# Layer L1 of a graph stack on one core: softplus polynomial as squared factors, and the seams between scan halves, merge and next pass rewritten

## The edit

The degree 9 polynomial becomes u times four factors (square + constant), each square (scaled and shifted u) made by ScalarE into a dead tile, each multiplication on VectorE. In the edge pass TensorE spreads the running maximum before the unit's sum matmuls, and VectorE reads it after the one-hot and the collection of the slot instead of before. In the scan the loop over the two rounds of half 0 is unrolled; the copy of the finished sum and the clearing move into the next half's first step, behind the decay (ScalarE) and the edge slots (TensorE), and the loads of the gate's inputs are issued after the second step's loads. In the merge the 49 gathers are issued one per turn of the lanes, the barrier behind the weight loads is replaced by a wait in the first pair of blocks, and the index computation of the next pass is moved ahead of the merge.

```diff
@@ -57,8 +57,11 @@
 PART = HS // 4
 RING = 16
 
-LOG1P = (0.9999999698794722, -0.49999493139350404, 0.3331909678405794, -0.24842982026917387, 0.19106006030265443,
-         -0.13663244241678296, 0.07822593357169284, -0.029505227536289626, 0.005232691459110232)
+LOG1P_SCALE = 0.5186097065375468
+LOG1P_FACTORS = ((-1.2040492250976962, 0.11629843217324451),
+                 (-0.7388818261791252, 0.7267470587927436),
+                 (-0.04265660315539486, 0.8761158620806742),
+                 (0.5234627122785834, 0.29748214478348434))
 
 
 NOT_POOL = (ENG.Activation, ENG.PE, ENG.DVE, ENG.SP)
@@ -1104,14 +1107,14 @@
                         self.find_highest(i, g)
                     elif j == 2:
                         self.run_highest(i, g)
-                    else:
-                        self.negate_top(i, g)
                 if j == 1:
                     self.behind(self.keep_factor, 1, i, g, edge, self.GROUPS)
                 self.behind(self.one_hot, self.WEIGH, i, v, edge)
                 if j == 0 and edge != "last":
                     self.leaky(i, g)
                 self.behind(self.collect, self.COLLECT, i, v, edge)
+                if j == 3 and edge != "last":
+                    self.negate_top(i, g)
 
             def act_slot(self, i, v, edge=None):
                 g, j = v // self.Q, v % self.Q
@@ -1124,12 +1127,11 @@
 
             def pe_slot(self, i, v, edge=None):
                 g, j = v // self.Q, v % self.Q
+                if j == 2 and edge != "last":
+                    self.spread_top(i, g)
                 self.behind(self.sum_rows, self.SUM, i, v, edge)
-                if edge != "last":
-                    if j == 1:
-                        self.turn_highest(i, g)
-                    elif j == 2:
-                        self.spread_top(i, g)
+                if j == 1 and edge != "last":
+                    self.turn_highest(i, g)
 
             def begin(self):
                 self.gather_all()
@@ -1774,6 +1776,8 @@
             ws = lsb("ws1", [P, 2, 2 * H])
             sc1 = lsb("score_at1", [P, T, H])
             low = lsb("low", [P, H])
+            shifts = lsb("shifts", [P, len(LOG1P_FACTORS)])
+            chain.apart(*[(dve, lambda n=n, v=v: dve.memset(shifts[:, n:n + 1], v)) for n, (v, _) in enumerate(LOG1P_FACTORS)])
             chain.step(dve, lambda: dve.memset(low[:, :], -BIG))
             chain.dma(sp, ld, *[lambda k=k, v=v: sp.dma_start(att[:, k, :], v.rearrange("h d -> (h d)").partition_broadcast(P))
                                 for k, v in enumerate((a["L1_gnn_gat_a_src"], a["L1_gnn_gat_a_tgt"]))])
@@ -1924,9 +1928,10 @@
                     yield ch.step(act, lambda: act.activation(u, d_, ACT.Abs))
                     yield ch.step(act, lambda: act.activation(u, u, ACT.Exp, scale=-1.0),
                                   lambda: act.activation(d_, d_, ACT.Relu))
-                    yield ch.step(dve, lambda: dve.tensor_scalar(dx, u, LOG1P[-1], None, ALU.mult))
-                    for n in LOG1P[-2::-1]:
-                        yield ch.step(dve, lambda: dve.scalar_tensor_tensor(dx, dx, n, u, ALU.add, ALU.mult))
+                    square = xin[:, k, :, 0:HS]
+                    for n, (_, rest) in enumerate(LOG1P_FACTORS):
+                        yield ch.step(act, lambda: act.activation(square, u, ACT.Square, scale=LOG1P_SCALE, bias=shifts[:, n:n + 1]))
+                        yield ch.step(dve, lambda: dve.scalar_tensor_tensor(dx, square, rest, dx if n else u, ALU.add, ALU.mult))
                     yield ch.step(dve, lambda: dve.tensor_tensor(d_, dx, d_, ALU.add))
                     yield ch.step(dve, lambda: dve.tensor_tensor(dx, d_, xc[:, k, :, :], ALU.mult))
                     now, g, z = slice(h * HS, (h + 1) * HS), h // 2, h % 2
@@ -2015,7 +2020,6 @@
             chain.step(dve, lambda: dve.tensor_scalar(al[:, :, :], al[:, :, :], -1.0, None, ALU.mult))
             chain.apart(*[(dve, lambda c=c: dve.tensor_scalar(diag[:, c, :], ident[:, :], dp[:, c:c + 1], None, ALU.mult))
                           for c in range(2)])
-            act.sem_inc(s_copied, 1)
             act.sem_inc(s_turned, 1)
             dve.sem_inc(s_gated, 2)
             pe.sem_inc(s_o, 1)
@@ -2081,7 +2085,7 @@
             def load_gate(half, g, c):
 
                 back = g * TS if c == 0 else g * TS + TS
-                sp.wait_ge(s_copied, half + 1)
+                sp.wait_ge(s_whole, half + 1)
                 sp.dma_start(x_s[:, :], by_time["xc"][:, c, ds(g * TS, TS)]).then_inc(s_x, 16)
                 sp.wait_ge(s_gated, 2 * half + 2)
                 sp.dma_start(z_s[:, :], gate_rows[:, 1 - c, ds(back, TS)]).then_inc(s_z, 16)
@@ -2115,6 +2119,16 @@
                 row = g * TS + w * (4 * ROW) + n // 2 * (2 * ROW)
                 sp.wait_ge(s_turned, e + n // 2 + 2)
                 sp.dma_start(sorted_y[ds(row, 2 * ROW), :].rearrange("(b p) d -> p b d", p=ROW), o_s[:, :, :]).then_inc(s_kept, 16)
+
+            def copy_sum(half):
+                act.wait_ge(s_whole, half + 1)
+                act.wait_ge(s_gated, 2 * half + 2)
+                act.activation(y_sb[:, :].rearrange("p (k n) -> p k n", n=HS), y_ps[:, :, 0:HS], ACT.Copy).then_inc(s_copied, 1)
+
+            def clear_sum(half):
+                pe.wait_ge(s_copied, half + 1)
+                for z in range(2):
+                    pe.matmul(y_ps[:, z, 0:HS], zeros[:, 0:P], zeros[:, 0:HS], start=True, stop=False, skip_group_check=True)
 
             def scan_round(g, f, turn, c, w):
 
@@ -2128,6 +2142,8 @@
                     edges.sp_slot(i, v)
                     edges.sp_slot(i, v + 1)
                     load_bc(STEPS * r + k + 2, k % 2)
+                    if w == 0 and k == 1:
+                        load_gate(half, g, c)
                     if k == 0:
                         dve.wait_ge(s_dt[f], 32 * (turn + 1))
                         act.wait_ge(s_dt[f], 32 * (turn + 1))
@@ -2139,11 +2155,15 @@
                     if k == 3:
                         gate(g, half, w, (2 * f + c - 1) % 4)
                     make_decay(r, k, m, 2 * f + c)
+                    if w == 0 and k == 0:
+                        copy_sum(half)
                     edges.act_slot(i, v)
                     edges.act_slot(i, v + 1)
                     keep_state(r, k, m)
                     edges.pe_slot(i, v)
                     edges.pe_slot(i, v + 1)
+                    if w == 0 and k == 0:
+                        clear_sum(half)
                     add_up(r, k)
                     if c and k % 2 == 0:
                         if k == 0:
@@ -2156,24 +2176,13 @@
             def scan_half(g, f, turn, c):
 
                 half = 2 * g + c
-                load_gate(half, g, c)
-                pe.wait_ge(s_copied, half + 1)
-                for z in range(2):
-                    pe.matmul(y_ps[:, z, 0:HS], zeros[:, 0:P], zeros[:, 0:HS], start=True, stop=False, skip_group_check=True)
-                if c == 0:
-                    with nc.Fori(0, MR // 2, engines=NOT_POOL) as w:
-                        scan_round(g, f, turn, c, w)
-                else:
-                    for w in range(MR // 2):
-                        scan_round(g, f, turn, c, w)
+                for w in range(MR // 2):
+                    scan_round(g, f, turn, c, w)
                 pe.wait_ge(s_x, 16 * (half + 1))
                 for z in range(2):
                     mm = pe.matmul(y_ps[:, z, 0:HS], diag[:, c, :], x_s[:, z * HS:(z + 1) * HS], start=False, stop=False,
                                    skip_group_check=True)
                 mm.then_inc(s_whole, 1)
-                act.wait_ge(s_whole, half + 1)
-                act.wait_ge(s_gated, 2 * half + 4)
-                act.activation(y_sb[:, :].rearrange("p (k n) -> p k n", n=HS), y_ps[:, :, 0:HS], ACT.Copy).then_inc(s_copied, 1)
 
             def scan_group(g, f, turn, more):
 
@@ -2186,6 +2195,9 @@
             for b in range(2):
                 load_bc(b, b, True)
             load_dt(0, 0)
+            for z in range(2):
+                mm = pe.matmul(y_ps[:, z, 0:HS], zeros[:, 0:P], zeros[:, 0:HS], start=True, stop=True)
+            mm.then_inc(s_whole, 1)
             edges.begin()
             with nc.Fori(0, NG // 2, engines=NOT_POOL) as pair:
                 for f in range(2):
@@ -2197,6 +2209,7 @@
             sp.wait_ge(s_gated, 4 * NG + 2)
             sp.dma_start(z_s[:, :], gate_rows[:, 1, NP:NP + TS]).then_inc(s_z, 16)
             pe.wait_ge(s_gated, 4 * NG + 4)
+            copy_sum(2 * NG)
             for w in range(2):
                 gate(NG, 2 * NG, w, 1)
             for w in range(2):
@@ -2219,21 +2232,21 @@
...
-        merge_loaded = sem("merge_loaded")
+        weights_here = sem("weights_here")
...
+        all_loaded = 16 * (len(names) + len(sides) + 5)
 
 
         with ExitStack() as local:
@@ -2241,20 +2254,24 @@
             y_all = lsb("y_all", [P, T, D])
             PART_OF = 10
```

(43 more changed lines are left out.)

## The program it belongs to

```python
e = leaky_relu(s_src[src] + s_tgt[tgt], 0.2); exp_e = exp(e - max(e))
attn = exp_e / (segment_sum(exp_e, tgt)[tgt] + 1e-16)
agg = segment_sum(proj[src] * attn[:, :, None], tgt)
h_local = layer_norm(elu(agg + x + gat_b))

# _mamba(x[perm])
xc, z = split(xs @ in_proj_w.T); xc = silu(conv4(xc) + conv_b)
dt = softplus(dbc[:, :16] @ dt_proj_w.T + dt_proj_b)
dA = exp(dt[:, :, None] * A); dBx = (dt * xc)[:, :, None] * Bm[:, None, :]
h = dA_t * h + dBx_t; y_t = h @ C_t            # scan over t, 16 states
y = (y + xc * D_param) * silu(z) @ out_proj_w.T

h_attn = layer_norm(x + y[inv])
gate = sigmoid(h_local @ wl.T + h_attn @ wg.T)
h = gate * h_local + (1 - gate) * h_attn
out = layer_norm(h + relu(h @ ff1_w.T + ff1_b) @ ff2_w.T + ff2_b)
```

## The kernel as it stood

| | before |
|---|---|
| median of 3 runs, us | 8077.06 (8076.39 to 8082.29) |
| profiled execution: time / span, us | 8047.32 / 8045.5 |
| mean granted TensorE clock | 0.86 |
| busy, whole span: PE, DVE, ACT, POOL | 67%, 65%, 40%, 57% |
| preparation, 3036 to 3340 us, 3250 to 3300: DVE, ACT busy in 50 us | 39.89, 29.60 us |
| scan with edge pass | first scan 3408.8, last 4921.4 us |
| merge's gathers | 4969.4 to 5030.0 us |
| first gather of the next pass | 5558.5 us, after 15.1 us in which GpSimd stood idle |
| one ScalarE pass over 128x896 in the preparation (its Relu, L1926) | 0.93 us |

### One profiled run, no edit

How to read it: one execution, slowest core, us unless ns; L and a number is a source line. 1 busy time by engine, 2 the same in 40 slices (tenths; PEclk the granted TensorE clock), 3 DMA queues, 4 the chain that set the end, 5 groups by cost and what they waited for, 6 DMA issues and landing times. The chain is left out here.

```text
span 8045.5 us, 108971 instructions
## 1 busy us (share of the span) xinstructions
PE 5416.1 (67%) x20075; PEld 3414.8 (42%) x20075; DVE 5247.3 (65%) x11331; ACT 3255.3 (40%) x10996; POOL 4576.3 (57%) x4404
## 2 busy tenths in 40 slices
PE   4656788888888346477777774775566665566664
PEld 4523344444444232244444442564344443344443
DVE  7678588888888545698898984563455553333332
ACT  1224566666666225478787873441000000000000
POOL 4140266566665350287777774223777775777774
PEclk9988899999999658798998987897788887788887
DMA  7123577777777553477677776122444445344445
GB/s 256 23 71 107 184 241 243 239 241 243 245 243 219 183 176 96 157 235 243 239 249 241 248 227 147 62 69 72 118 142 142 140 142 96 112 136 136 136 135 88
DMA packets 481482, 1352.15 MB, mean 168 GB/s; under 512 B 129207, under 2 KB 220603, under 8 KB 480506
## 3 DMA queue, kind: packets, MB, share of 16 engines
q0 software_dynamic: 239680, 842.82, 36.1%
q1 hardware_dynamic: 198828, 436.55, 16.0%
q10 hardware_dynamic: 42668, 69.51, 2.8%
HBM read 1133.35 MB, written 546.45 MB: 209 GB/s over the span
## 5 line engine op out<-in xcount | busy, mean ns | idle before, releaser
L1190 POOL DMA_INDIRECT rows_e<-bundle,unit_src x1856 | 1775.2, 956 | 647.2 <-issue 542.2
L1211 PE MATMUL acc_e<-rows_e,hot_e 128*128 128x256 f32 x3712 | 1210.4, 475 | 920.7 <-DMA rows_e<-bundle,unit_src 746.1
L608 POOL DMA_INDIRECT rows_e<-table,unit_src x928 | 1027.6, 1107 | 840.8 <-PE acc_e L797 459.3
L797 PE MATMUL acc_e<-rows_e,hot_e 128*128 128x512 f32 (+1 forms) x3712 | 1343.0, 512 | 174.8 <-DVE rows_e L779 98.2
L967 POOL DMA_INDIRECT rows_e<-table,unit_src x928 | 1157.8, 1248 | 450.1 <-issue 247.1
L1211 PEld LDWEIGHTS acc_e<-rows_e,hot_e 128*128 128x128 f32 x3712 | 816.6, 234 | 1283.3 <-issue 618.7
L786 ACT ACTIVATE rows_e<-rows_e 128x64 f32<-128x64 f32 x4640 | 1119.0, 333 | 1.9
L797 PEld LDWEIGHTS acc_e<-rows_e,hot_e 128*128 128x128 f32 x3712 | 698.1, 195 | 746.3 <-issue 602.0
L1220 DVE SCALAR_TENSOR_TENSOR sums_e<-sums_e,unit_keep,acc_e 128x256 f32<-128x256 f32 x928 | 442.2, 477 | 736.0 <-PE acc_e L1211 730.8
L1053 ACT ACTIVATE rows_e<-rows_e 128x64 f32<-128x64 f32 x3712 | 919.9, 333 | 3.8
L2357 ACT ACTIVATE turned_f<-turn_f 128x512 f32<-128x512 f32 x98 | 58.5, 597 | 1893.2 <-PE turn_f L2355 1836.1
(11 more groups left out here) (444 smaller groups left out, 8525.6 us busy)
## 6 DMA issues: line engine op xcount, KB each, us to landing
bc<-bc_rows SPq DMA_DIRECT2D x226, 896.0 KB
summed<-sums_e SPq DMA_DIRECT2D x464, 390.0 KB
bundle<-sums_e SPq DMA_DIRECT2D x928, 128.0 KB
summed<-sums_e SPq DMA_DIRECT2D x464, 130.5 KB
given_f<-bundle ACTq DMA_DIRECT2D x98, 384.0 KB
rows_e<-table,unit_src POOLq DMA_INDIRECT x1856, 5.0
rows_e<-bundle,unit_src POOLq DMA_INDIRECT x1856, 2.7
summed<-zeros POOLq DMA_DIRECT2D x50, 390.0 KB, 17.6
```

The lines of the kernel that those rows point to most:

```text
L608: pool.indirect_dma_start(self.rows[:, v, e, :], None, table, bass.IndirectOffsetOnAxis(unit_src[:, u, e:e + 1], 0)).then_inc(self.landed[ ...
L797: mm = pe.matmul(self.acc[:, v % 2, a0:a1], self.hot[:, v % self.SUMS, e, :], self.rows[:, v, e, a0:a1], start=(e == 0), stop=(e == 1))
L1190: pool.indirect_dma_start(self.rows[:, v, e, :], None, self.tab, bass.IndirectOffsetOnAxis(unit_src[:, u, e:e + 1], 0)).then_inc(self.land ...
L1211: mm = pe.matmul(self.acc[:, v % 2, 0:D], self.hot[:, v % self.SUMS, e, :], self.rows[:, v, e, :], start=(e == 0), stop=(e == 1))
```

## Forecast, written ahead of the run

VectorE was taken to set the scan's pace, GpSimd's gathers next. Preparation 20 + scan 85 + merge 48 + 16 = 169 us, some given back, so about 165: 8077 - 165 = 7912 us, 7865 to 7985 in 8 of 10 cases.

## Timing with the edit

Run time went down by 1.2%.

| | before | changed |
|---|---|---|
| median, us | 8076.73 (8074.52 to 8082.29, 4 runs) | 7981.17 (7968.38 to 7992.89, 4 runs) |
| ratio | | 0.9878, 95% interval 0.9863 to 0.9894 |
| profiled execution, time / span, us | 8047.32 / 8045.5 | 7992.89 / 7990.8 |
| first / last scan | 3408.8 / 4921.4 | 3407.8 / 4918.1 |
| scan stage (between those starts) | 1512.6 | 1510.2 |

The change saves 1.2%, about 98 us by the ratio (the medians differ by 96 us). The two profiled executions differ by 55 us only: the one of before lay 30 us under its median, the one of the changed kernel 12 us over. So single traces locate a gain, and ratios on the same chip size it.

A forecast was written before the change was run, and what follows sets the result against it.

The forecast's parts named there:

- the term of 85 us for the scan: Scan with edge pass: 85 us gained from VectorE's idle times of 61, 50 and 38 us, 149 us together.
- the 20 us for the preparation: Preparing the scan's inputs: 20 us gained, only by interleaving five tracks, though VectorE loses 69 us of work.
- 48 us for this: Merge: the 49 gathers, issued one per turn instead of filling GpSimd's queue for 61 us, give back 48 us.
- 16 us for the two seams: Around the merge: first loads some 8 us earlier without the weights' barrier, next pass's gathers about 8 us earlier.
- the half's own chain: Preparation's polynomial: one half's square and step alternate, 4 x 2.03 us plus hand-offs against 9.3 us, so no shorter.
- VectorE's 61 us of waiting for the spread maximum: Scan's edge pass: 61 us of idle time attacked by moving the matmul before the sums and its reader later.
- the 38 us of waiting for the broadcast load: Scan: 38 us of VectorE idle time attacked, mostly where a half ends and the sum is copied.
- the next bound on the stage: Scan: GpSimd's gathers allow only 124 us of the 149 us before they bound the stage.
- the copy still sat ahead of the weights: Scan's seam on ScalarE: the copy's place keeps some wait there; no separate size was given.

## Review

### Why the gain was 98 us and not the 165 us predicted

The prediction named 7912 us, with 7865 to 7985 us as its range; the kernel took 7981.17 us, inside at the slow end. That it lies inside is in part luck: it is less than 4 us from the edge, and the same kernel had a median of 7986.74 us on another chip. The direction and the merge's mechanism held; the failed step is the term of 85 us for the scan, of which about 11 us show in the traces, and the 20 us for the preparation failed too.

**The main cause of the gain is the merge,** where the 49 gathers of the scan's result are issued one per turn of the lanes instead of all ahead of them. Its part alone, put into the kernel of before, gave a ratio of 0.9915, 69 us of 8059, of the 98 us (0.9878) that the whole change gave. The prediction read GpSimd's queue rightly: 49 gathers, 0.95 us each and 0.30 us between them, stood ahead of a lane's load, and VectorE did nothing from 4982.6 to 5035.53 us, waiting for that load and the one behind it. With one gather per turn that load was issued at 4970.73 instead of 5030.96 us. The Trainium skill, "DMA: Bandwidth & Descriptors", section "SWDGE vs HWDGE vs iDMA", says that DMAs issued from GpSimd, direct and indirect, have their descriptors built there in software; the trace agrees in that each of these gathers holds GpSimd for 0.95 us. The prediction had 48 us for this and 16 us for the two seams, 64 in all. From the last scan to the next pass's first gather the traces show 637.1 and 634.7 us without the merge's part and 582.1 to 593.2 us in the eight with it, 50 us on average. Part of the promise is given back. Counted from the last scan, the lane's load came 57 us earlier in the changed kernel's trace, the first layer norm's operation on GpSimd 48 us and the next pass's first gather 44 us, 6 us of them from its shorter wait (8.61 us where 15.06 us had been). So some 10 us are lost behind that layer norm, where the gathers (the last at 5040.4 us) stand between the lanes' steps; that they are the reason is argued, not tested. Some 2 to 15 us more come after that gather (2476 to 2485 us to the end against 2487.0 and 2491.3 us), where the instructions are nearly the same; no run was made to explain that. What is left of the 98 us beyond the merge's 69 is not located either: by the changed kernel's second ratio, 0.9897, it is 15 us and not 29 us. With only the spread's orders taken back the kernel was 4 us slower, with only the seam taken back 8 us faster, and the squared factors alone gave nothing.

**The preparation: 20 us predicted, 0 to 3 us measured.** The squared factors alone left the kernel at a ratio of 1.0004. VectorE lost 69 us of work and got 84 us of waiting for squares, while 31 us of waiting went with the removed multiply; its idle time in the 310 us from 3032 us rose from 87.9 to 150.5 us. Square and multiplication of one half take turns, and the other four tracks' steps stand behind them in the same two queues. The trace fits: VectorE waited for a square 32 times, 2.6 us on average, longer than a square takes. But a chain of unchanged length alone would also explain it, and no run separates the two. The prediction had said that the half's own chain (4 x 2.03 us and hand-offs against 9.3 us) does not shrink and still booked 20 us for the interleaving. Also, a square took 1.04 us, where the Relu's 0.93 us had been put in: 58.1 us for the 56 squares and not 53 us. No table loads were added: 26 in the preparation before and after. The Trainium skill, "ScalarE: Activation LUTs", section "Table sets: the hidden batching unit", says that cheap functions such as relu, copy and abs are part of every table set; the trace agrees, for no load stands before them, and it shows the same for Square: 20 of the 56 squares ran after a load for Exp and 36 after one for Silu.

**The scan: 85 us predicted, about 11 us in the traces.** The stage took 1512.6, 1522.4 and 1522.5 us in three traces with the old scan, 1510.2 and 1505.2 us in two of the changed kernel. From 3400 to 4860 us VectorE was idle 171.2 to 179.9 us in the first three and 168.7 and 161.7 us in the other two. The prediction booked VectorE's 61 us of waiting for the spread maximum as if moving the matmul ahead removed it. It does not, and one slot of an odd half shows why. Before the change (timeline, start us, us):

```profile
4010.93 1.45 PE L1062 MATMUL acc_e<-rows_e,hot_e 128*128 128x260 f32 x4
...
4012.31 0.38 PE L1008 MATMUL side_e<-run_e,ones 1*128 1x2 f32 x2
...
4012.72 0.16 DVE L1014 TENSOR_SCALAR neg_e<-side_e 128x1 f32<-128x1 f32 x1 [0.96 <-PE side_e L1008]
```

In the changed kernel, where the spread comes right behind the projection (`o_ps_t`) and the sum behind it:

```profile
3611.77 1.54 PE L2106 MATMUL o_ps_t<-wo,gated 128*112 128x256 f32 x4
...
3613.24 0.38 PE L1011 MATMUL side_e<-run_e,ones 1*128 1x2 f32 x2
...
3613.55 2.02 PE L1065 MATMUL acc_e<-rows_e,hot_e 128*128 128x260 f32 x8
...
3614.84 0.49 DVE L1080 SCALAR_TENSOR_TENSOR sums_e<-sums_e,unit_keep,acc_e 128x260 f32<-128x260 f32 x1 [1.34 <-PE acc_e L1065]
3615.24 0.15 DVE L1017 TENSOR_SCALAR neg_e<-side_e 128x1 f32<-128x1 f32 x1
```

VectorE needs two results of TensorE in this slot, the unit's sum (four matmuls, 1.45 us before the change and 1.04 us in the last slot below) and the spread (0.38 us). Whichever is asked for last comes after both. Before, the reader of the spread came first on VectorE and waited for both; now the spread comes first on TensorE, and the collection waits for both. Only the one-hot, 0.4 us, is hidden. With the old order on both engines the wait was 83.9 us for the spread, with the new one on both 92.4 us for the sum, and the medians were 7990.44 and 7986.74 us. With the spread's matmul left where it had been and only its reader moved, the order of results is the order of use: sum, collection, spread, reader. An odd half's slot of that kernel:

```profile
3721.68 1.04 PE L1065 MATMUL acc_e<-rows_e,hot_e 128*128 128x260 f32 x4
...
3722.65 0.38 PE L1011 MATMUL side_e<-run_e,ones 1*128 1x2 f32 x2
3722.88 0.49 DVE L1080 SCALAR_TENSOR_TENSOR sums_e<-sums_e,unit_keep,acc_e 128x260 f32<-128x260 f32 x1 [0.73 <-PE acc_e L1065]
...
3723.28 0.15 DVE L1017 TENSOR_SCALAR neg_e<-side_e 128x1 f32<-128x1 f32 x1
```

The spread runs while VectorE collects. That kernel's ratio was 0.9845 against 0.9897 for the changed kernel on the same chip, 42 us, with a stage of 1461.8 us and 136.4 us of idle time on VectorE; on the other chip it had 0.9860 and 1471.7 us. So the matmul moved ahead is not merely useless, it takes back what the moved reader gives.

Of the 38 us of waiting for the broadcast load, which the prediction put mostly at the halves' ends, 33.3 us stayed. The gathers, which the prediction named as the next bound on the stage, did not become it: they waited 175.1 us for slots in the changed kernel and 116.0 us in the faster one. With the projection's matmuls cut to 32 of 256 columns the stage took 1477.6 us in its one trace, so TensorE's queue does bear on the pace; that cut left 75 us of collection waits, so the projection is not the whole of it.

**The seam.** Here the copy of a half's sum, its clearing and the gate's loads moved from the end of a half into the next one. The interval between the starts of successive scans, mean over the halves of one kind, first / second / last step of a half: even halves 6.0 / 8.0 / 10.3 us before and 7.6 / 8.4 / 6.1 us after, odd halves 6.0 / 7.1 / 12.3 before and 8.2 / 8.5 / 7.9 after. What the last step no longer waits is waited in the next two; the changed kernel's timeline from an odd half's end:

```profile
3619.84 0.92 ACT L2126 ACTIVATE y_sb<-y_ps 128x896 f32<-128x896 f32 x1 [4.91 <-PE y_ps L2183]
...
3623.22 2.10 PE L1065 MATMUL acc_e<-rows_e,hot_e 128*128 128x260 f32 x4 [2.63 <-ACT rows_e L1056]
...
3625.33 2.23 PE L2131 MATMUL y_ps<-zeros 128*128 128x448 f32 x4
...
3625.73 0.47 DVE L1004 TENSOR_TENSOR_SCAN run_e<-zeros,run_e,side_e 1x128 f32<-1x128 f32 x1 [1.62 <-PE side_e L997]
```

The copy, now behind the decay, holds ScalarE's queue for 4.91 us; the weights behind it come late, then TensorE's sums, then the turned maximum that VectorE needs. The prediction saw that the copy still sat ahead of the weights, but priced it too low. With the old seam put back the changed kernel took 7978.79 us (0.9888), no slower than with the new one (0.9897). The six step times above add to 49.7 us before and 46.7 us after, 3 us for a pair of halves; over seven pairs that is 20 us at most, and the total shows none of it. Between the traces with the old and the new seam put into the otherwise same kernel, 3400 to 4860 us, the new seam takes away 44.0 us of waiting for the decay and adds 20.6 us for the sum, 13.0 us for the turned maximum, 6.5 us for the shrink factor and 5.5 us for the gate's input, 45.6 us in all.

### What to carry to other kernels

When an engine waits for the later of two results of an in-order engine, swapping the producer moves the wait to the other reader (83.9 us became 92.4 us here); order the readers as the results come, and leave the producer alone. Before a long wait is booked as a gain, look for the next result that the same queue must deliver. Work put in bulk into a queue that short steps share can cost nearly its full length (61 us of gathers, 50 us between the last scan and the next pass), so issue it in portions. Handing half of a chain to another engine does not shorten the chain, and here it gave nothing though VectorE had 69 us less to do.

### What the runs showed of the hardware

A ScalarE Square with a bias per partition took 1.04 us over 128x896 where Relu and Exp took 0.93 and 0.95 us in the same stretch, and it needed no table load after Exp's or Silu's. An indirect gather of 128 rows held GpSimd for 0.95 us, with 0.30 us to the next. One kernel's time varied more than expected: the three traces with the old scan had stages of 1512.6 to 1522.5 us, and the kernel before had medians of 8058.91, 8072.71 and 8076.73 us on its chips, so a difference of 10 us between single traces decides nothing here.
